# TensorE's linear piece taken ahead of the values in each fourth step of the long tiles

### Which function is being tuned?

```python
# x, ctx: (4, 1024, 1024) f32; 16 heads of 64; causal attention in chunks of 512 keys, then a linear layer
def attn(query, key, value):              # heads split from the last axis
    scores = einsum('bhqd,bhkd->bhqk', q, k) * 64 ** -0.5, masked where key > query
    out = softmax(scores) @ v
def ffn(input, ...):
    mask = sigmoid(mask_weight)
    soft = sigmoid(pweight) - sigmoid(nweight)                  # (1024, 1024, 4)
    weight = einsum('oin,n->oi', soft, exps * mask) * scale[0]
    bias = bit_ste(einsum('on,n->o', pbias - nbias, bexps), 4) * biasscale[0]
    return einsum('bsi,oi->bso', input, weight) + bias
x = x + attn(layernorm(x), ctx, ctx)
x = x + ffn(layernorm(x), ...)
```

### What was edited?

In steps 2, 6, 10 and 14 of a tile of 16 steps TensorE takes the linear piece of that step behind the scores and ahead of the values, instead of behind the transposes. Nothing else is changed; no work is added or removed, and no other engine's order is touched.

```diff
+def linear_ahead(t, s):
+
+    return steps(t) == 16 and s % 4 == 2
...
             for j in JOBS:
                 if j.n + 2 < len(JOBS):
                     scores(JOBS[j.n + 2])
+                if linear_ahead(j.t, j.q):
+                    for k, m0, m1 in matmuls_at(j.t, j.q):
+                        linear(k, m0, m1)
                 if j.n > 1:
                     values(JOBS[j.n - 2])
                 transpose_p(j)
...
-                for k, m0, m1 in matmuls_at(j.t, j.q):
-                    linear(k, m0, m1)
+                if not linear_ahead(j.t, j.q):
+                    for k, m0, m1 in matmuls_at(j.t, j.q):
+                        linear(k, m0, m1)
```

### What does the profiler show before the change?

One profiled execution on the slowest core, in us unless ns is written; L12 is line 12 of the kernel. 1 busy time (PEld: TensorE's weight loads), 2 busy tenths in 40 slices (PEclk: granted clock), 3 DMA queues, 4 the chain that ended last, 5 costly groups with the idle time before them and its releaser, 6 DMA issues.

```text
span 1177.8 us, 32049 instructions
## 1 busy us (share of the span) xinstructions
PE 1099.1 (93%) x13092; PEld 809.3 (69%) x13092; DVE 996.0 (85%) x1558; ACT 855.9 (73%) x1764; POOL 493.5 (42%) x510
## 2 busy tenths in 40 slices
PE   4788988999999999999999999999999998999988
PEld 3677755676676777777776777777776676777753
DVE  5766788999988888999989888999989888998961
ACT  6789766778786677777876777878776777777740
POOL 3444424344236654343335655333335664331150
PEclk8899999999999999999999999999999999999989
DMA  9999726675669876656778886676678976664442
GB/s 320 321 322 351 242 73 138 148 160 113 140 121 202 200 169 143 141 140 135 134 132 201 195 162 134 133 153 140 116 149 202 189 169 121 133 119 86 89 84 72
DMA packets 382594, 191.13 MB, mean 162 GB/s; under 512 B 358128, under 2 KB 358128, under 8 KB 378352
## 3 DMA queue, kind: packets, MB, share of 16 engines
q1 hardware_dynamic: 381440, 189.05, 69.9%
q10 hardware_dynamic: 1008, 0.04, 0.1%
HBM read 67.15 MB, written 16.78 MB: 71 GB/s over the span
## 4 chain that ended last, share of the span: by engine, by line
PE 49%; DVE 19%; ACT 13%; DMA 8%; issue 6%; POOL 3%; SPq 2%; ACTq 0%; POOLq 0%; DVEq 0%
PE ffnb L473 16%; PE ptb L434 8%; PE slot L420 5%; PE slot L421 5%; DMA pd<-pd 5%; DVE pd L661 4%; DVE mx L647 4%; ACT p L542 4%; PE obank L454 4%; ACT pd L551 3%; ACT pt L558 3%; PE ffnb L497 3%; PE obank L457 3%; PE obank L455 3%; DVE stats L679 3%
## 5 line engine op out<-in xcount | busy, mean ns | idle before, releaser
L542 ACT ACTIVATE p<-slot,mx 128x512 f32<-128x512 f32 (+7 forms) x512 | 377.0, 744 | 137.2 <-issue 74.3
L647 DVE TENSOR_REDUCE mx<-slot 128x1 f32<-128x640 f32 (+7 forms) x352 | 356.1, 1014 | 31.7 <-PE slot L424 30.8
L473 PE MATMUL ffnb<-wt,yt 128*128 128x512 f16 x1464 | 372.4, 381 | 1.1 <-DMA yt<-y 0.8
L653 DVE SCALAR_TENSOR_TENSOR pt<-ptb,pt 128x512 f16<-128x512 f32 (+1 forms) x504 | 281.6, 598 | 51.4 <-ACT pt L558 49.9
L558 ACT ACTIVATE pt<-ptb 128x512 f16<-128x512 f32 (+1 forms) x504 | 239.8, 526 | 106.1 <-PE ptb L434 105.3
L420 PE MATMUL slot<-kt,qt 128*128 128x128 f16 (+3 forms) x1056 | 267.6, 283 | 7.1 <-DMA qs<-qt 2.5
L421 PE MATMUL slot<-kt,qs 128*128 128x128 f16 (+3 forms) x1056 | 267.6, 283 | 0.0
L883 POOL TENSOR_TENSOR ring<-ring,att 128x256 f32<-128x256 f32 x128 | 93.1, 727 | 393.1 <-DVE att L672 392.9
L434 PE MATMUL ptb<-id,p 128*128 128x128 f32 x1700 | 238.1, 278 | 10.8 <-DVE pt L653 10.6
L473 PEld LDWEIGHTS ffnb<-wt,yt 128*128 128x128 f16 x1464 | 137.3, 98 | 100.3 <-issue 2.5
L454 PE MATMUL obank<-v,pt 128*128 128x64 f16 x1700 | 176.4, 193 | 19.8 <-DVE att L672 12.2
(11 more groups left out here) (94 smaller groups left out, 1529.4 us busy)
## 6 DMA issues: line engine op xcount, KB each, us to landing
ring<-in_x_dram SPq DMA_DIRECT2D x32, 512.0 KB, 4.4
cin<-in_ctx_dram SPq DMA_DIRECT2D x32, 512.0 KB, 4.8
out_dram<-ring SPq DMA_DIRECT2D x32, 512.0 KB, 3.4
qs<-qt SPq DMA_DIRECT2D x124, 128.0 KB, 2.9
v<-in_weights_dram SPq DMA_DIRECT2D x11, 1024.0 KB, 8.7
kt<-in_weights_dram SPq DMA_DIRECT2D x11, 1024.0 KB, 8.0
pd<-in_weights_dram SPq DMA_DIRECT2D x5, 1024.0 KB, 8.0
yt<-in_weights_dram SPq DMA_DIRECT2D x5, 1024.0 KB, 8.6
```

The lines of the kernel that those rows point to most:

```text
L473: last = pe.matmul(dst, yt[:, k % 2, a * KT_N + kk, :], wt[:, c, kk, half * 512:half * 512 + 512], start=r == 0, stop=r == 3 * KT_N - 1)
L542: last = nc.scalar.activation(p32[:, j.par, hh * j.keys:(hh + 1) * j.keys], slot[:, j.par, base:base + j.keys], ACT.Exp, bias=mx[:, j.par, ...
L647: nc.vector.tensor_reduce(mx[:, j.par, 0:j.heads], src[:, 0:j.heads, 0:j.keys], AX_X, ALU.max, negate=True).then_inc(mx_ready, 1)
L653: nc.vector.scalar_tensor_tensor(pt[:, j.par, j.blocks + blocks.start:j.blocks + blocks.stop, :], ptb[:, c % 2, 0:P * len(blocks)].rearran ...
```

### How long did it take before?

| | before |
|---|---|
| median of 3 runs, us | 1178.58 (1178.3 to 1180.82) |
| profiled execution, us | 1179.6, span 1177.8 |
| PE / PEld busy | 1099.1 us (93%) / 809.3 us (69%) |
| DVE busy | 996.0 us (85%) |
| ACT busy | 855.9 us (73%) |
| POOL busy | 493.5 us (42%) |
| chain that ended last | PE 49%, DVE 19%, ACT 13%, DMA 8%, issue 6% |
| granted TensorE clock | 0.987 |

### What was predicted before the run?

TensorE was taken to nearly bound the kernel, VectorE close behind. Step 6 was to win 0.5 us less 0.15 us given back in 16 long tiles, 5.6 us in all; predicted 1173.0 us, range 1166 to 1179 us.

### Did it help?

Change in run time: -0.23%.

| | before | after |
|---|---|---|
| median of 21 runs, us | 1180.27 (1178.23 to 1184.48) | 1177.82 (1173.61 to 1180.97) |
| ratio, 95% interval | | 0.9977 (0.9968 to 0.9987) |
| span of the profiled execution, us | 1177.8 | 1174.7 |

The account below looks back on a forecast made before the run.

Parts of the forecast that it names:

- That the waits can be filled: Steps 6 and 10: 32 bank waits of about 0.55 us, about 18 us; the 0.65 us linear piece fills nearly all.
- That step 6 passes 0.5 us on to the next scores and, after a part given back, 0.35 us per tile: Step 6: chain all on TensorE, so next scores come 0.5 us earlier; less 0.15 us, 16 x 0.35 = 5.6 us.
- That 0.15 us per tile is given back, with VectorE and the delayed transposes as the takers: Long tiles: 0.15 us given back; VectorE's queue holds the next bank release, and its queued work mostly absorbs later transposes.
- the feared way to 1184 us: Steps 2 and 14: later transposes reach VectorE, 32 x 0.35 = 11 us against 5.6 us won; slower had chance 0.15.
- That nothing waits in steps 2 and 14: Steps 2 and 14: opening values find the bank free, so the piece only makes values and transposes 0.65 us later.
- That step 6 alone earns, and steps 2, 10 and 14 little: Only step 6 counted, 5.6 us; step 10's filled gap gives little, steps 2 and 14 only delays mostly absorbed.
- That TensorE, 93% busy, nearly bounds the kernel: Where the change acts: TensorE 93% busy, 49% of the chain of waits, nearly bounds the kernel; VectorE close behind at 85%.

### Why the direction was right and the gain was half the forecast

**Outcome.** The kernel became 0.23% faster, 2.7 us, where 5.6 us were forecast; 1173.0 us with a range of 1166 to 1179 us stood against 1177.8 us measured beside 1180.3 us for the kernel before. The time itself lies in the range; the gain is about half of the forecast (2.7 / 5.6 = 0.48), and its interval includes the 0.2% beyond which "faster" was given a chance of 0.65.

**Main cause.** TensorE's filled gaps turn into waits for the loop of maxima, exponentials and evictions on VectorE and ScalarE, which sets the pace at most steps of the long tiles: in step 6 the moved piece takes 0.65 us, and only 0.13 us of it reached VectorE's maxima of step 7, as their scores wait for ScalarE's exponentials. Of 21.0 us of gaps that the change filled, 17.2 us came back elsewhere, 9.8 us of them as waits of the scores in steps 4 and 7. With the moved pieces left out altogether, 39 us of matmuls less, the kernel was only 6.7 us faster, and TensorE's gaps in the long tiles grew from 42.0 to 70.9 us. The loop is not far ahead, though: with 173 us taken off VectorE's maxima and nothing off TensorE the kernel was 13.3 us faster, no more than the 14.2 us by which TensorE's gaps shrank.

**That the waits can be filled: right.** The forecast put 32 gaps of 0.55 us, 18 us, in steps 6 and 10 and said that a piece of 0.65 us covers them. Measured: 15.6 us of gaps, 1.3 us left.

**That step 6 passes 0.5 us on to the next scores and, after a part given back, 0.35 us per tile: this step failed.** Only 0.13 us in the median long tile, 1.9 us in all of them against the 5.6 us forecast, reached the maxima of step 7. The scores of step 7 wait for the exponentials of the head two before, whose place in PSUM they take. The trace of before already had the rows that say so:

```profile
539.18 0.21 ACT L542 ACTIVATION_READ_ACCUMULATOR p<-slot,mx 128x1 f32 x1
539.44 0.10 PEld L420 LDWEIGHTS slot<-kt,qt 128*128 128x128 f16 x1 [0.18 <-ACT p L542]
539.59 0.22 PE L420 MATMUL slot<-kt,qt 128*128 128x128 f16 x1
```

The chain of waits ran through TensorE from the bank to these scores, but the exponentials ended at 539.39, 0.20 us ahead of the first matmul, and the weight load already waited for them; the chain names only the wait that ends last. With the piece moved in step 6 alone the maxima again came 0.13 us earlier, and the kernel 1.3 us faster (ratio 0.9989, interval 0.9971 to 1.0006); with the pieces left out it was 0.13 us again. With ScalarE's cast, 1.03 us, moved behind these exponentials, the change brought the maxima forward by 0.37 us in place of 0.13 us, and the pair was 6.8 us faster than the kernel before (ratio 0.9942, interval 0.9923 to 0.9962), while the cast's move alone did nothing measurable (0.9990, 0.9974 to 1.0006).

**That 0.15 us per tile is given back, with VectorE and the delayed transposes as the takers: right in kind for VectorE, too small, and wrong for the transposes.** With the cast out of the way the scores came 0.64 us earlier, but only 0.37 us of it reached the maxima, and there VectorE's two maxima stood back to back. The delayed transposes cost nothing on balance: with the pieces moved in steps 2, 10 and 14 alone the kernel was 1.7 us faster (ratio 0.9986, interval 0.9972 to 1.0000). So the feared way to 1184 us did not come about.

**That nothing waits in steps 2 and 14: wrong.** In step 2 the opening values did not wait, but the transposes behind them did, for VectorE's eviction, 9.7 us over the long tiles; the piece filled this too (3.0 us left), and came back in part as 4.4 us of waits of the scores in step 4. In step 14 the opening values themselves stood idle for 4.4 us; for what was not followed.

**That step 6 alone earns, and steps 2, 10 and 14 little: wrong in part, and luck for the total.** In the change, and with steps 2, 10 and 14 moved alone, the maxima of step 13 came about 0.34 us earlier in three of the four tiles with the most keys (place 7 of a batch) and those of step 0 came 0.20 to 0.45 us earlier in the tiles at place 5. That is 1.9 us after what the maxima just ahead lose, and the forecast's sum did not hold it; without it the gain would stand further below the 5.6 us. Which of the three moved pieces earns it was not separated.

**That TensorE, 93% busy, nearly bounds the kernel: too strong for what it was used for.** The engine's work is close to the bound: its gaps are 42.0 us of 684.5 us in the long tiles. But VectorE's and ScalarE's loop came first, as 39 us of matmuls taken away bought only 6.7 us. The Trainium skill, in "Perfetto Trace Analysis", section "Identifying the Most-Contended Engine", says that matmul busy time is no good measure of how close TensorE is to its peak, and that its headroom is to be judged by the share of peak FLOPs and by the busy share of its weight loads. This case agrees in part: the weight loads were 69% busy beside VectorE's 85%, and VectorE is indeed the busier. But 173 us off VectorE bought only 13.3 us, so there was less room behind it than 69% suggests, and here the measurement decides.

### What carries over to other kernels?

A filled gap is worth only the distance to the next wait that was about to end. Before counting it as gained, look along the engine for its next waits, down to a tenth of a microsecond, at their releasers' ends, and see whether these also come earlier; here exponentials that ended 0.20 us ahead of the next scores bounded a piece of 0.65 us to 0.13 us. Look as well at how long the engine that takes the work had stood idle for it, here 0.29 us. To learn what holds a stretch, compare one thing that recurs on each engine, here the maxima, before and after: what keeps its distance to 0.01 us while its neighbour shifts by up to 0.65 us is not held by that neighbour there. One engine made lighter shows less than two: 39 us off TensorE bought 6.7 us and 173 us off VectorE 13.3 us, so the two stand close together. And a reordering can pay more when the engine that stops it is reordered too: the change alone brought 2.7 us, with the cast moved 6.8 us. Whether that is more than the two moves bring apart is not shown, as the cast's move alone is uncertain by 1.9 us.

### What was not expected of the hardware?

The timing of the long tiles is nearly rigid: at most steps the median distance from one maximum to the next agreed to 0.01 us between kernels whose TensorE order differed. A few tiles were not: the tile at place 6 of the last batch took 44.02 us before, 44.46 us with the change, 45.62 us with step 6 alone and 41.92 us with the pieces left out, measured from maxima to maxima. Why it varies was not looked into; it moves a single profile by a microsecond or more, so small effects were read from the median tile and from the ratios, not from one span.
